# A gated cross-attention block with a mixture of experts: the opening of the attention reordered, and its result turned on VectorE instead of TensorE

## What was changed

Four things change in the opening. The first key stack is staged in two lots (key piece 0, then pieces 1 to 3), and the fills go piece by piece, so that the first eight need the first lot alone. The weights of the first two head groups are loaded on their own ahead of the rest. The projections of the row chunks 2 and 3 and of the second half of the keys leave the opening and go through the ring of `ps_b` banks in steps 0 to 3, with the layer norm of those chunks in step 0. Matmuls on a constant tile (fillers) are put between the first projections, and `LEAD` is 8.

In place of the TensorE transposes of the attention's result, VectorE transposes 32 x 32 blocks of `outT` (`turn`), divides, and transposes back (`turn_back`); ScalarE and GpSimd split the result. The columns of the output weight are permuted on the host to match the order of heads.

```diff
 FILLS = 2 * QT * KC
 EXPS = KT * HG
-LEAD = 10
-M_ORDER = [("att", 0), ("att", 1), ("attT", 0), ("att", 2), ("attT", 1), ("proj", 0), ("att", 3), ("attT", 2),
-           ("proj", 1), ("attT", 3), ("proj", 2), ("proj", 3), ("xn2T", 0), ("xn2T", 1), ("router", 0)]
+LEAD = 8
+M_ORDER = [("proj", 0), ("proj", 1), ("proj", 2), ("proj", 3), ("xn2T", 0), ("xn2T", 1), ("router", 0)]
 M_FILLS = len(M_ORDER)
 M_AT = {what: f for f, what in enumerate(M_ORDER)}
-M_AT_PLACE = [[0, 1, None, 2], [3, None, 4, 5], [6, 7, None, 8], [9, None, 10, None], [11, None, None, None],
-              [None] * QT]
-LAST_PLACES = [(None, 0), (1, 2), (3, 4), (5, 6), (7, 8), (9, 10), (11, None), (None, None), (None, None),
-               (12, 13), (None, None), (14, None), (None, None)]
+M_AT_PLACE = [[None] * QT, [None] * QT, [None] * QT, [None, None, 0, 1], [2, None, 3, None], [None] * QT]
+TURNS = [("tr", 0), ("tr", 1), ("back", 0), ("tr", 2), ("tr", 3), ("back", 1)]
+TURN_PLACE = [[None, 0, None, 1], [2, 3, None, 4], [5, None, None, None], [None] * QT, [None] * QT, [None] * QT]
+PARTS_AT = 5
+LAST_PLACES = [(None, None), (None, None), (None, None), (0, None), (None, 1), (None, 2), (None, 3), (None, None), (None, None),
+               (4, 5), (None, None), (6, None), (None, None)]
+LAST_PARTS = 1
...
+        if (s, k) in LN_PLACES:
+            row.append(("ln", LN_PLACES[s, k]))
+        if (s, k) in LATE_PLACES:
+            row.append(("late", LATE_PLACES[s, k]))
         full += done == STEPS * FILLS
-        if shifts < STEPS and (done >= FILLS * (shifts + 1) + 4 or full == 3):
+        if shifts < STEPS and (done >= FILLS * (shifts + 1) + 3 or full == 2):
...
         ahead(3)
         if s == STEPS - 1 and LAST_PLACES[k][1] is not None:
             row.append(("m", LAST_PLACES[k][1]))
+        if s == STEPS - 1 and k == LAST_PARTS:
+            row += [("hi", 0), ("hi", 1)]
         out.append(row)
     assert done == STEPS * FILLS and shifts == STEPS
     return out
-LATER = ([(kind, 2 + a) for kind in "xq" for a in range(2)] + [("v", k) for k in range(KT)]
-         + [(kind, 2 * c + a) for c in range(2, NC) for kind in "xq" for a in range(2)]
-         + [("k", KC + j) for j in range(KC)])
+FIRST = [("k", 0), ("k", 1), ("x", 0), ("x", 1), ("q", 0), ("k", 2), ("k", 3)]
+LATER = [("q", 1), ("x", 2), ("x", 3), ("q", 2), ("q", 3)] + [("v", k) for k in range(KT)]
+FILLERS = {("k", 0): 6, ("x", 0): 2, ("q", 0): 2, ("k", 2): 2, ("a", 0): 3}
 COST = {"v": 2, "x": 1, "q": 4, "k": 3}
-FIRST = [("k", 0), ("x", 0), ("x", 1), ("k", 1), ("q", 0), ("q", 1), ("k", 2), ("k", 3)]
+LN_PLACES = {(0, 0): 2, (0, 8): 3}
+LATE_PLACES = {(0, 4): ("x", 4), (0, 5): ("x", 5), (0, 7): ("q", 4), (0, 9): ("q", 5),
+               (1, 2): ("x", 6), (1, 3): ("x", 7), (1, 5): ("q", 6), (1, 7): ("q", 7),
+               (2, 2): ("k", KC), (2, 8): ("k", KC + 1), (3, 2): ("k", KC + 2), (3, 8): ("k", KC + 3)}
+LATE = list(LATE_PLACES.values())
 def prologue_order():
     out = [("stats", 0), ("norm", 0)]
     for what in FIRST:
+        if what in FILLERS:
+            out += [("filler", what)] * FILLERS[what]
         out.append(("p", what))
-        if what[0] != "x":
+        if what[0] != "x" and what != ("k", 1):
             out.append(("lo", what))
-    for c in range(1, NC):
-        out += [("stats", c), ("norm", c)]
+        if what == ("x", 1):
+            out.append(("lo", ("k", 1)))
+    out += [("filler", ("a", 0))] * FILLERS["a", 0]
+    out += [("stats", 1), ("norm", 1)]
     later, spent, total = list(LATER), 0, sum(COST[kind] for kind, _ in LATER)
     for f in range(FILLS + LEAD):
         out.append(("a", f))
-        while later and spent * (FILLS - 2) <= (f + 1) * total:
...
-LATE_AT = {what: n for n, what in enumerate(token[1] for token in ORDER if token[0] == "lo" and token[1] not in FIRST)}
+P_BEFORE = sum(token[0] == "p" for token in ORDER[:ORDER.index(("s", 0))])
+P_BANK = [n % 4 if n < P_BEFORE else 3 for n in range(len(P_FILLS))]
+P_PREV = [max((i for i in range(n) if P_BANK[i] == P_BANK[n]), default=None) for n in range(len(P_FILLS))]
...
         def pair_of(pr):
-            return pr // FILLS, pr % FILLS // (QT * KC), pr // KC % QT, pr % KC
+            return pr // FILLS, pr // QT % 2, pr % QT, pr % FILLS // (2 * QT)
...
+        def stage_k(eng, g, staged, first, last, halves=(0, 1)):
             a = g // 2
-            for part in parts:
-                eng.wait_ge(k_high, KC * (a + 1))
-                if part:
-                    eng.wait_ge(*((late_low, LATE_AT["k", 2 * KC - 1] + 1) if a else (k_low, KC)))
+            cols = slice(KJ0[first], KJ0[last] + KJW[last])
+            for part in range(2):
+                eng.wait_ge(*(low_at if part else high_at)(("k", KC * a + last)))
                 for half in halves:
                     lane = HALF * (g % 2) + 32 * half
                     for r in range(3):
                         if K_PARTS[r] == part:
-                            eng.dma_start(k_stack[HALF * half + D * r:HALF * half + D * (r + 1), g % 2, :, :].bitcast(F32),
-                                          k_part[part][lane:lane + 32, a, :].bitcast(F32)).then_inc(k_staged, 16)
...
             g, c = s // NC, s % NC
             for part in range(2):
-                eng.wait_ge(q_high, 2 * c + 2)
-                if part:
-                    eng.wait_ge(*((late_low, LATE_AT["q", 2 * c + 1] + 1) if c else (q_low, 2)))
-                for half in range(2):
+                eng.wait_ge(*(low_at if part else high_at)(("q", 2 * c + g // 2)))
+                for half in halves:
                     lane = HALF * (g % 2) + 32 * half
                     for r in range(3):
...
                     sp.dma_start(q_stack[HALF * half + SPLIT:HALF * half + ROWS, s % NC, :, :].bitcast(F32),
                                  shift_row[4 * half:4 * half + 4, s % 2, :].bitcast(F32)).then_inc(shift_staged[s % 2], 16)
-            stage_q(sp, 0)
             sp.wait_ge(key_ones[0][0], 1)
-            stage_k(sp, 0, halves=(0,))
+            sp.wait_ge(key_ones[0][1], 1)
+            stage_k(sp, 0, k0_staged[0], 0, 0)
+            stage_q(sp, 0, halves=(0,))
+            stage_k(sp, 0, k0_staged[1], 1, KC - 1, halves=(0,))
+            sp.dma_start(wk_s[:, :, P:C], wk[:, :, P:C]).then_inc(wk_loaded[1], 16)
+            for c in range(2, NC):
+                sp.dma_start(x_in[:, QT * c:QT * (c + 1), :], x_chunks[c]).then_inc(x_loaded[c], 16)
             sp.dma_start(wo_s[:, :, :], wo).then_inc(wo_loaded, 16)
...
+            def attT_low_of(c, a):
+                pool.wait_ge(attT_high, 2 * c + (a + 1))
+                nc.gpsimd.tensor_tensor(attT_lo[:, a, :], attT[a][:, :], attT_hi[:, a, :].bitcast(F32),
+                                        ALU.subtract).then_inc(attT_low, 1)
...
-            act.dma_start(bq_s[:, :], bq).then_inc(wq_loaded, 16)
+            act.dma_start(bk_s[:, :], bk).then_inc(bk_loaded, 16)
+            act.dma_start(wk_s[:, :, 0:P], wk[:, :, 0:P]).then_inc(wk_loaded[0], 16)
+            act.dma_start(bq_s[:, :], bq).then_inc(bq_loaded, 16)
+            act.dma_start(wq_s[:, :, 0:P], wq[:, :, 0:P]).then_inc(wq_loaded[0], 16)
+            act.dma_start(wq_s[:, :, P:C], wq[:, :, P:C]).then_inc(wq_loaded[1], 16)
             act.dma_start(wv_s[:, :, :], wv).then_inc(wv_loaded, 16)
             act.dma_start(bv_s[:, :], bv.partition_broadcast(P)).then_inc(wv_loaded, 16)
-            act.wait_ge(wk_loaded, 32)
-            act.wait_ge(wq_loaded, 32)
+            act.dma_start(x_in[:, QT:2 * QT, :], x_chunks[1]).then_inc(x_loaded[1], 16)
...
+            def copy_late(what):
+                kind, n = what
+                r = RING_AT["late", what]
+                bank = ps_b[:, r % BANKS, :]
+                act.wait_ge(b_filled, r + 1)
+                if kind == "x":
+                    nc.scalar.copy(xnT[:, n % 2, :], bank).then_inc(b_emptied, 1)
+                    return
+                hi, _, bias = parts_of(what)
+                bank, i = bank[:, 0:width(what)], LATE_AT[what]
+                wait(act, late_low, i - FULLS + 1)
+                nc.scalar.activation(full[:, i % FULLS, 0:width(what)], bank, ACT.Identity, bias=bias)
+                nc.scalar.activation(hi, bank, ACT.Identity, bias=bias).then_inc(b_emptied, 1)
...
+            def attT_high_of(c, a):
+                act.wait_ge(attT_back, 2 * c + (a + 1))
+                if not (isinstance(c, int) and c == 0):
+                    act.wait_ge(m_filled, M_FILLS * (c - 1) + QT)
+                nc.scalar.copy(attT_hi[:, a, :], attT[a][:, :]).then_inc(attT_high, 1)
...
-            def normalize(c, t):
-                f = M_AT["att", t]
-                dve.wait_ge(m_filled, M_FILLS * c + (f + 1))
-                sums = bank_m(c, f).rearrange("p (h w) -> p h w", w=VW)
-                link(nc.vector.reciprocal(rden[:, t, :], sums[:, :, D]))
```

(150 more changed lines are left out.)

89 lines of the change are left out of this document (44 added, 45 removed).

## The program it belongs to

```python
def xattn(q, k, v, Wq, bq, Wk, bk, Wv, bv, Wo, bo):      # D = 16, H = 16
    qh, kh, vh = heads(q @ Wq.T + bq), heads(k @ Wk.T + bk), heads(v @ Wv.T + bv)
    attn = softmax(einsum('bhqd,bhkd->bhqk', qh, kh) * D ** -0.5)
    return merge(einsum('bhqk,bhkd->bhqd', attn, vh)) @ Wo.T + bo

def ffn(x):
    shared = silu(x @ shared_gate.T) * (x @ shared_up.T) @ shared_down.T
    cw = top-2 of softmax(x @ router.T), made to sum to 1, zero for the other experts
    gate, up = split(einsum('th,eih->eti', x, gate_up))
    out = einsum('eth,te->th', einsum('eti,ehi->eth', silu(gate) * up, down), cw)
    return out + sigmoid(x @ shared_expert_gate.T) * shared

x = x + tanh(g_xattn) * xattn(layernorm(x), ctx, ctx, ...)
x = x + tanh(g_ffn) * ffn(layernorm(x))
```

## Where the time went without the edit

| What | Before |
|---|---|
| median of 3 runs (lowest to highest) | 899.47 us (898.21 to 900.33) |
| the profiled execution: its own time, its span | 895.97 us, 894.2 us |
| TensorE (PE) busy | 838.9 us, 94% |
| VectorE (DVE) busy | 683.7 us, 76% |
| ScalarE (ACT) busy | 568.6 us, 64% |
| GpSimd (POOL) busy | 163.3 us, 18% |
| chain that ended last | PE 83%, DVE 7%, ACT 3%, issue 3%, DMA 2% |
| granted TensorE clock, 30 to 40 us and 640 to 660 us | 0.50 and 0.59 |

### Its profile

One profiled execution on the slowest core, in us unless ns is written; L12 is line 12 of the kernel. 1 busy time (PEld: TensorE's weight loads), 2 busy tenths in 40 slices (PEclk: granted clock), 3 DMA queues, 4 the chain that ended last, 5 costly groups with the idle time before them and its releaser, 6 DMA issues.

```text
span 894.2 us, 17381 instructions
## 1 busy us (share of the span) xinstructions
PE 838.9 (94%) x6836; PEld 468.8 (52%) x6836; DVE 683.7 (76%) x1002; ACT 568.6 (64%) x1060; POOL 163.3 (18%) x178
## 2 busy tenths in 40 slices
PE   5498999999999999999999999988789999999998
PEld 2253444444444444444444444433368888888887
DVE  5367899999999999999999999947337666577464
ACT  2134588888888888888888888865323333422432
POOL 6844000000000000000000000044222422423232
PEclk9699799999999999999999999998579999999999
DMA  7541000000500000500000620000010200100000
GB/s 228 72 74 36 1 11 10 20 17 5 74 20 2 20 19 3 74 20 1 19 20 2 229 74 3 1 2 1 1 71 1 71 25 1 70 23 0 25 1 25
DMA packets 18732, 30.69 MB, mean 34 GB/s; under 512 B 3552, under 2 KB 10976, under 8 KB 18656
## 3 DMA queue, kind: packets, MB, share of 16 engines
q1 hardware_dynamic: 17648, 28.11, 12.6%
q10 hardware_dynamic: 1008, 1.53, 0.8%
HBM read 11.88 MB, written 2.10 MB: 16 GB/s over the span
## 4 chain that ended last, share of the span: by engine, by line
PE 83%; DVE 7%; ACT 3%; issue 3%; DMA 2%; SPq 1%; POOL 0%; DVEq 0%; POOLq 0%; ACTq 0%
PE ps_o L1058 26%; PE ps_a L1018 15%; PE ps_b L1043 15%; PE ps_a L1155 12%; PE ps_b L1175 6%; PE ps_b L1001 1%; PE ps_b L1005 1%; DVE piece_max L766 1%; ACT probs L676 1%; DMA k_stack<-k_part 1%; DVE xn L826 1%; ACT attention_out L649 1%; PE ps_b L988 1%; DVE dw_hi L803 1%; PE ps_b L973 1%
## 5 line engine op out<-in xcount | busy, mean ns | idle before, releaser
L766 DVE TENSOR_REDUCE piece_max<-ps_a 128x2 f32<-128x800 f32 (+1 forms) x512 | 485.5, 990 | 67.3 <-PE ps_a L1018 65.9
L676 ACT ACTIVATE probs<-ps_b 128x512 f32<-128x512 f32 (+1 forms) x832 | 450.8, 595 | 81.7 <-PE ps_b L1043 61.3
L1058 PE MATMUL ps_o<-probs,v_all 128*32 128x256 f32 (+1 forms) x3328 | 273.7, 400 | 5.4 <-ACT attention_out L649 5.2
L1018 PE MATMUL ps_a<-k_stack,q_stack 48*128 48x400 f32 (+1 forms) x1024 | 207.9, 402 | 17.6 <-DMA k_stack<-k_part 13.8
L1043 PE MATMUL ps_b<-q_stack,k_stack 50*128 50x512 f32 (+1 forms) x832 | 193.9, 448 | 0.0
L1018 PEld LDWEIGHTS ps_a<-k_stack,q_stack 48*128 48x128 f32 x1024 | 97.2, 187 | 131.4 <-issue 70.8
L1058 PEld LDWEIGHTS ps_o<-probs,v_all 128*32 128x32 f32 (+1 forms) x3328 | 67.7, 109 | 122.9 <-issue 67.0
L1043 PEld LDWEIGHTS ps_b<-q_stack,k_stack 50*128 50x128 f32 (+1 forms) x832 | 88.8, 184 | 80.2 <-ACT probs L676 73.6
L517 POOL CAST shift_parts<-neg_max 128x16 bf16<-128x16 f32 x16 | 4.1, 255 | 486.2 <-DVE neg_max L758 486.2
L570 POOL TENSOR_TENSOR hidden_lo<-hidden,hidden_hi 128x512 fp32r<-128x512 f32 x48 | 62.4, 1301 | 156.2 <-ACT hidden_hi L696 156.2
L705 ACT ACTIVATE silu<-ps_a 128x512 f32<-128x512 f32 x48 | 28.7, 598 | 96.4 <-PE ps_a L1155 96.4
(11 more groups left out here) (190 smaller groups left out, 820.5 us busy)
## 6 DMA issues: line engine op xcount, KB each, us to landing
q_stack<-q_part SPq DMA_DIRECT2D x96, 64.0 KB, 2.2
k_stack<-k_part SPq DMA_DIRECT2D x21, 200.1 KB, 7.5
outT<-attention_out SPq DMA_DIRECT2D x4, 1024.0 KB, 6.3
x_in<-in_x SPq DMA_DIRECT2D x4, 512.0 KB, 10.3
gu<-in_gu SPq DMA_DIRECT2D x2, 1024.0 KB, 8.1
x_again<-in_x SPq DMA_DIRECT2D x4, 512.0 KB, 4.1
result<-res SPq DMA_DIRECT2D x16, 128.0 KB, 1.7
dw<-in_dw SPq DMA_DIRECT2D x2, 512.0 KB, 10.2
```

What stands on the lines that cost most here:

```text
L676: nc.scalar.activation(probs[0:KW[k], m % 2, h, :], ps_b[0:KW[k], r % BANKS, :], ACT.Exp, scale=SCALE).then_inc(b_emptied, 1)
L766: nc.vector.reduce_max(piece_max[:, s % 2, :, QT * w + t, j], ps_a[:, at_:at_ + 2, 0:KPW[j]], axis=AX.X).then_inc(a_reduced, 1)
L1018: last = mm(ps_a[:, 2 * (pr % 2) + half, 0:KPW[j]], q_stack[rows, s % NC, w, t * P:(t + 1) * P], k_stack[rows, s // NC % 2, w, KP0[j]:KP0[ ...
L1058: last = mm(ps_o[VW * h:VW * (h + 1), cols], v_all[0:KW[k], s // NC, k, h, :], probs[0:KW[k], m % 2, h, cols], start=(k == n == 0), stop=( ...
```

## Measured

The kernel now needs 1.4% more time.

| Kernel | median us (lowest to highest), executions | ratio to before [95% interval] |
|---|---|---|
| before, timed beside it | 898.84 (892.96 to 900.33), 4 | |
| with the change | 921.82 (905.72 to 930.91), 4 | 1.0139 [1.0071, 1.0206] |

The change makes the kernel slower, by 0.7 to 2.1%. Its opening therefore shows more of that loss than the ratio holds; its expert phase ran at the full clock but for a few microseconds.

A forecast was written before the change was run, and what follows sets the result against it. It took a chain of waits to bound the kernel up to the first probabilities, then TensorE in both phases. 899.5 less 7 (opening) less 16 (experts) gave 876 us, between 864 and 887 with 8 chances in 10.

The forecast's parts named there:

- Each chunk drops 6.5 us of TensorE work: Experts, chunks 1 to 3: 16 transposes of 0.272 us and eight as dear leave TensorE, 6.5 us a chunk, 19.6 in all.
- VectorE has 20 us free in 60 and takes the turns: Experts: VectorE takes the 32 x 32 turns in order, ahead of combines TensorE waits for; 16 us net of 19.6.
- the passage between the phases: Attention to experts: VectorE leads, its turns before the first projection replace work between matmuls; zero, give or take 4 us.
- The opening gains 7 us: Opening: second pass from about 70 us instead of 94, less 16 to 18 us paid back in steps, leaves about 7.
- The second score pass: Opening: its first matmul was expected from about 70 us instead of 94.
- the moved projections: Steps 0 to 3, where TensorE is full: x transposes, query and key projections cost 16.3 us together, moved and not saved.
- The first scores: Opening: scores start with a quarter of the keys, some 11 us sooner.
- The fillers: Opening: they run mostly while TensorE would idle and cost nothing or little.
- The rival named: Late projections stall the three-bank ring, 30 us in the steps; slow turns lengthen passage, hold combines; about 908 us; slower 0.05.

## Afterwards

### Why the prediction was wrong

It forecast 876 us: 16 us gained in the experts by taking the transposes off TensorE, and 7 in the opening. Measured was 1.39% slower [0.71, 2.06] by the ratio, about 12 us. The main cause is the half of the change that turns the attention's result on VectorE: with that half alone the kernel took 903.22 us, 1.03% more [0.68, 1.38] than before, about 9 us. Taken at the same mean clock, 0.962, it took 899.64 us and the kernel before 890.46 to 893.47. The new opening alone cost 0.85% [0.44, 1.25], most of which seems to be the clock, as told below.

**"Each chunk drops 6.5 us of TensorE work": mis-sized, it was about 2.75 us.** The step multiplied the 272 ns of one transpose by 24. Those durations overlap: the row that it took them from has 1.2 us of busy time for eight, not 2.2. The timeline of the kernel before shows at what pace they follow each other (weight loads of TensorE; start us, us, engine, line, what):

```profile
728.39 0.46 PEld L973 LDWEIGHTS ps_o<-ident,outT 128*128 128x128 f32 x4
...
733.04 0.24 PEld L973 LDWEIGHTS ps_b<-ident,att 128*128 128x128 f32 x2
```

Four take 0.46 us and two 0.24, so 4 x 0.46 + 4 x 0.24 = 2.8 us a chunk. A kernel that leaves out the turns of the chunks 1 to 3 and has their projections one place sooner gained about as much against before: (122.0 - 116.5) / 2 = 2.75 us. It spares VectorE the old division too, so this isn't TensorE's saving alone; TensorE's own busy time fell from 59.22 us in the first period from router to router (714.9 to 775.2 us) to 56.67 (726.8 to 784.4).

**"VectorE has 20 us free in 60 and takes the turns", for 3.6 us in all (19.6 less 16): mis-sized, they cost 3.65 us in each chunk.** That the turns lie ahead of combines which TensorE waits for was foreseen, but not how much waiting that makes: the average of 60 us hid the first part of a chunk. A chunk's experts run in six pairs of hidden products (silu of the gate times up), and VectorE adds up the results in combines. In the first pairs routing, combines and hidden products already lie on VectorE, and the turns were put among them. Groups of VectorE in the first chunk period of the kernel with the turns alone (busy us, mean ns, idle before):

```profile
L836 DVE STREAM_TRANSPOSE turned<-outT 128x512 f32<-128x512 f32 x4 | 2.8, 702 | 0.0
L840 DVE TENSOR_TENSOR ratios<-turned,rden 128x256 f32<-128x256 f32 x4 | 1.7, 426 | 0.8 <-DVE rden L837 0.6
L848 DVE STREAM_TRANSPOSE attT<-ratios 128x512 f32<-128x512 f32 x2 | 1.4, 700 | 0.0
L837 DVE RECIPROCAL rden<-turned 128x16 f32<-128x16 f32 x4 | 1.0, 254 | 0.6 <-DVE turned L836 0.3
```

They are 6.9 us of work and 1.4 us of idle time before it (0.9 of that VectorE waiting for its own last result), each set in front of a combine, a hidden product or a piece of the routing. The first 26 us of a chunk tell what TensorE did, before the change, with the turns alone, and with the turns left out:

```profile
715.00:741.00 26.00, 25.62 (x160) 22.49 (x159) 16.56 (x54) 8.90 (x18) 6.69 (x7) 1.00 0.06 21
```

```profile
713.00:739.00 26.00, 23.04 (x131) 19.23 (x130) 17.57 (x53) 7.62 (x15) 6.19 (x6) 1.00 0.06 21
```

```profile
714.00:740.00 26.00, 25.78 (x152) 22.26 (x151) 14.38 (x51) 8.96 (x17) 7.73 (x7) 1.00 0.06 21
```

TensorE idles 3 us with the turns and 0.2 without; leaving the turns out took 3.65 us off a chunk. What TensorE waited for over the whole first period, in the same three kernels (us, times, longest; `res` is written by the combines, `hidden_lo` is GpSimd's split of a hidden product):

```profile
PE ps_b L1175 <- DVE res L894: 0.7, 1, 0.7
PE ps_b L1175 <- DVE res L890: 0.4, 1, 0.4
```

```profile
PE ps_b L1197 <- DVE res L931: 2.5, 3, 1.2
PE ps_b L1197 <- POOL hidden_lo L581: 1.6, 1, 1.6
PE ps_b L1197 <- DVE res L935: 1.2, 2, 0.7
```

```profile
PE ps_b L1203 <- POOL hidden_lo L581: 1.6, 1, 1.6
PE ps_b L1203 <- DVE res L941: 0.8, 1, 0.8
```

The turns bring 2.9 us of waiting for combines (3.7 against 0.8). VectorE is busy for only 17.57 of the first 26 us: what matters is that it works in order and that TensorE waits for the result behind a turn.

**A cost that the prediction did not name: the projections' later place.** The last of a chunk's projections moved from the first place of the fifth pair to the third. Its statistics, the root on GpSimd and the norm follow in one chain, and a hidden product lies behind the norm. VectorE, with the change:

```profile
790.20 0.48 DVE L932 SCALAR_TENSOR_TENSOR x<-ps_o,tanh_gates,x_again 128x256 f32<-128x256 f32 x1
...
793.05 2.31 DVE L941 TENSOR_SCALAR xn<-x,mean_var,rstd 128x256 f32<-128x256 f32 x4 [0.46 <-POOL rstd L620]
795.29 0.67 DVE L989 TENSOR_TENSOR hidden<-silu,ps_a 128x512 f32<-128x512 f32 x1
```

The 1.6 us in which TensorE waits for `hidden_lo`, above, come from this: they are there with the turns and without, and gone where the projections lie one place sooner. That edit took 1.55 us off a chunk with the turns in and 1.85 with them left out. Saving, turns and place, -2.75 + 3.65 + 1.85 = +2.75, make up the 2.7 us that a chunk grew by; they are differences of the same four traces and must add up, so that the transposes' pace (2.8) and the 1.55 are the independent checks. Three chunks make 8 of the 9 us. No run isolates the passage between the phases, forecast as zero, give or take 4.

The norm, 1.37 us for four before, took 2.31 with GpSimd's split of a hidden product under way at its start (792.99 to 794.25 us); before, that split ended as the norm began (765.70 and 765.65 us). The Trainium skill, "SBUF — State Buffer", section "SBUF: two separate sides", says that VectorE, in some kinds of instruction, and GpSimd share a port pair which the one that starts first holds alone. These two rows agree with it; whether the norm is of such a kind, no run here shows.

**"The opening gains 7 us": it gained nothing.** The second score pass was to start at 70 us instead of 94 and the moved projections to cost 16 to 18 us. The first scores came as early as forecast (20.34 us instead of 33.38 with the change), but the pass did not: with the opening alone, in its fastest execution, it started at 75.0 us, and steps 0 to 3 took 19.9 us more, so that the last step began 3 us later than before. The forecast took matmuls at 2.4 GHz. The granted clock was 0.50 from 28 to 48 us there, after TensorE had idled 2.6 of 4 us (24 to 28), waiting for GpSimd's norm of the second row chunk, and again from 80 to 88 us. The fillers, forecast to cost little or nothing, stand on the chain of waits with 1.7 us (at 10.68 and 12.42 us with the change); no run leaves them out.

**The clock, on top of that.** Each step begins with its shift, the row maxima that the second pass subtracts, which GpSimd prepares. Twice, where TensorE waited some 2 us for a shift behind other work of GpSimd, the granted clock fell to 1.2 GHz in the trace of the change and stayed there for about 37 and 27 us, TensorE busy nearly throughout. Steps 0 and 1 took 53.1 and 48.7 us there, against 44.4 and 37.6 in the trace of the opening alone, where the clock came back sooner: about 20 us between two executions of the same opening. The four times with the change follow the mean clock, 905.72 us at 0.955, 916.44 at 0.937, 927.20 at 0.924 and 930.91 at 0.914; so the median of 921.82 us holds a good deal of this loss, and the 1.39% some of it too. Moving the two shifts ahead in GpSimd's order, with the whole change, gave 900.48 us and a ratio of 1.0041 [0.9976, 1.0107], which does not set it clearly apart from the change. The opening alone, compared with before at equal mean clocks, is level or up to 4 us slower: 891.47 us at 0.963 against 890.46 to 893.47 at 0.962, 900.91 against 896.98 and 897.70 at 0.950, 905.69 against 905.56 at 0.941. That points to the clock for most of its 0.85%; no run isolates it.

The rival named, stalls of the late projections for 30 us with turns that hold the combines (908 us), comes near in its second half. Of its first half, with the opening alone steps 2 and 3 took 3.2 us more each than before, for two key projections of 1.55: the ring was not stalled there. In the trace of the change the steps 0 to 3 did take 39.7 us more; some 20 of these are the clock's, as said.

### What to carry to other kernels

Size work that leaves TensorE by the busy time of its group or by the pace at which its instructions follow each other in the timeline, not by their mean duration times their number. An engine's free share of a phase says nothing about the stretch where new work is put: look at what lies behind it in that engine's order and who waits for it. When work moves out of an opening, look at what it pushes back on every engine; it is worth trying to put a small result that TensorE waits for ahead of bulk work.

### What was not expected of the hardware

TensorE stayed at 1.2 GHz for 28 us in which it was busy without a gap (84 to 112 us with the change, granted clock 0.50, busy 28.00). The Trainium skill, "TensorE: Matmul & The Clock Gate", section "Part 1: The HAM clock gate", says that the throttled state is the default and activity releases it; in these 28 us it was not released. In the kernel before, the same kind of work came back to 2.4 GHz by about 102 us, after 14 us, and no run here isolates what makes the difference.
